# Dividing the attention's numerators inside the attention loop of a two-layer kernel

## What was changed

ScalarE's copy stays. VectorE takes the reciprocal of the whole `num` tile some steps later (for quad 3, in the next group); SyncE moves the reciprocal's denominator rows by four transfers onto the numerator rows of `spread`; GpSimd multiplies `num` by `spread` after the last masking of the next quad; SyncE then stores 16 rows of each 32, by four transfers, into a packed `ctx_rows` of 2 x 128 rows. The order of SyncE's program around the shift changes. VectorE's and GpSimd's group loops are unrolled. The denominators phase, the projection's inverse loads and its product go away; the projection runs over 2 halves of 128 rows in place of 4 groups. The zeros that are written during the attention go out from a tile of half the width, in twice as many transfers.

```diff
+        if e > GS and e % GS == 2 and e // GS >= 2:
+            q, t = steps[e // GS - 2]
+            if t == (q + 1) * SB_PER_QUAD - 1:
+                schedule.append(("inverse", q))
...
+    INVERSE_AT = 2 * GS
...
+                def spread_inverses(j, q):
+                    sp.wait_ge(inv_done, j * QUADS + q + 1)
+                    for m in range(GS):
+                        sp.dma_start(spread[m * 32:m * 32 + HD, q % 2], inv[m * 32 + HD:(m + 1) * 32, q % 2]
+                                     ).then_inc(inv_moved[q % 2], 16)
...
                 def store(j, q):
                     b_, g_ = j // GROUPS, j % GROUPS
-                    sp.wait_ge(num_done, j * QUADS + q + 2)
-                    sp.dma_start(ctx_rows[g_, :, bass.ds(b_ * SEQ + q * SEG, SEG)] if isinstance(j, int) else
...
+                    at = g_ % 2 * GS * HD
+                    sp.wait_ge(scaled, j * QUADS + q + 1)
+                    for m in range(GS):
+                        sp.dma_start(ctx_rows[g_ // 2, at + m * HD:at + (m + 1) * HD, bass.ds(b_ * SEQ + q * SEG, SEG)],
+                                     num[m * 32:m * 32 + HD, q % 2]).then_inc(out_stored[q % 2], 16)
...
                 def run(jm, je, um, ue):
+                    if je:
+                        spread_inverses(je - 1, QUADS - 1)
+                        store(je - 1, QUADS - 1)
+                        if je - 1 + NB < NG:
+                            load(je - 1 + NB, (ue - 1) % NB)
                     if je is not None:
                         for q in range(QUADS - 1):
+                            spread_inverses(je, q)
                             store(je, q)
                     if jm is not None:
                         shift(jm, um)
-                    if je is not None:
-                        store(je, QUADS - 1)
-                        if je + NB < NG:
-                            load(je + NB, ue)
...
+                def scale(j, q):
+                    pool.wait_ge(inv_moved[q % 2], (j * (QUADS // 2) + q // 2 + 1) * 16 * GS)
+                    pool.tensor_tensor(num[:, q % 2], num[:, q % 2], spread[:, q % 2], ALU.mult).then_inc(scaled, 1)
...
                         for n in range(NSTEP):
-                            if steps[n][1] >= steps[n][0] * SB_PER_QUAD:
+                            q, t = steps[n]
+                            if t >= q * SB_PER_QUAD:
                                 future(je, n)
+                            if t == (q + 1) * SB_PER_QUAD - 1 and je * QUADS + q > 0:
+                                scale(je - (q == 0), (q - 1) % QUADS)
...
+                def inverse(j, q):
+                    dve.wait_ge(num_done, j * QUADS + q + 2)
+                    dve.reciprocal(inv[:, q % 2], num[:, q % 2]).then_inc(inv_done, 1)
...
+                def run(jm, je):
+                    for at, (kind, n) in enumerate(order(jm, je)):
+                        if je and at == INVERSE_AT:
+                            inverse(je - 1, QUADS - 1)
...
-def denominators_phase(nc, ctx_rows, inv_rows):
...
                 def load_ctx(n, u):
-                    sp.dma_start(num[u][:], ctx_rows[:, :, bass.ds(n * SEG, SEG)].rearrange("g p n -> p g n")
+                    sp.dma_start(cn[u][:], ctx_rows.rearrange("g p n -> p g n")[:, :, bass.ds(n * SEG, SEG)]
                                  ).then_inc(seg_in[u], 16)
-                    for m in range(GS):
-                        sp.dma_start(inv[u][32 * m:32 * m + 32],
...
-                def scale(n, u, i):
-                    dve.wait_ge(seg_in[u], i * 80 + 80)
-                    dve.tensor_tensor(cn[u][:], num[u][:], inv[u][:], ALU.mult).then_inc(cn_done, 1)
...
-                        for g in range(GROUPS):
+                        for g in range(HALVES):
                             mm = pe.matmul(y_ps[:, u, a // 2, (a % 2) * D:(a % 2 + 1) * D], cn[u][:, g, a * P:(a + 1) * P],
```

More of the change, by code:

```diff
@@ L232, in attention_phase @@
         num = s.sb("num", [P, 2, SEG])
+        inv = s.sb("inv", [P, 2, SEG])
+        spread = s.sb("spread", [P, 2, SEG])
         mx_ps = s.ps("mx_ps", [P, 2, 1024])
@@ L242, in attention_phase @@
         st_filled, exp_done, pv_done = s.sem("st_filled"), s.sem("exp_done"), s.sem("pv_done")
-        num_done, tri_done, exp_seen = s.sem("num_done"), s.sem("tri_done"), s.sem("exp_seen")
+        num_done, tri_done = s.sem("num_done"), s.sem("tri_done")
+        inv_done, scaled, inv_moved = s.sem("inv_done"), s.sem("scaled"), [s.sem("inv_moved0"), s.sem("inv_moved1")]
         out_stored = [s.sem("out_stored0"), s.sem("out_stored1")]
@@ L253, in groups, with unrolled @@
             run(None, NG - 1, None, (NG - 1) % NB)
+        def unrolled(run):
+            for r in range(NG + 1):
+                run(r if r < NG else None, r - 1 if r else None)
         def order(jm, je):
@@ L282, in shift @@
                                  ).then_inc(sh_in[u], 16)
+                def spread_inverses(j, q):
[3 more added lines that the diff above has]
+                                     ).then_inc(inv_moved[q % 2], 16)
                 def store(j, q):
                     b_, g_ = j // GROUPS, j % GROUPS
-                    sp.wait_ge(num_done, j * QUADS + q + 2)
-                    sp.dma_start(ctx_rows[g_, :, bass.ds(b_ * SEQ + q * SEG, SEG)] if isinstance(j, int) else
-                                 ctx_rows[bass.ds(g_, 1), :, bass.ds(b_ * SEQ + q * SEG, SEG)]
-                                 .rearrange("o p n -> (o p) n"), num[:, q % 2]).then_inc(out_stored[q % 2], 16)
+                    at = g_ % 2 * GS * HD
[3 more added lines that the diff above has]
+                                     num[m * 32:m * 32 + HD, q % 2]).then_inc(out_stored[q % 2], 16)
                 load(0, 0)
@@ L300, in run @@
                         shift(jm, um)
-                    if je is not None:
-                        store(je, QUADS - 1)
-                        if je + NB < NG:
-                            load(je + NB, ue)
                 for r in range(NG + 1):
                     run(r if r < NG else None, r - 1 if r else None, r % NB, (r - 1) % NB)
+                spread_inverses(NG - 1, QUADS - 1)
+                store(NG - 1, QUADS - 1)
                 for u in range(2):
-                    sp.wait_ge(out_stored[u], 16 + 16 * NG * QUADS // 2)
+                    sp.wait_ge(out_stored[u], 16 * GS * (1 + NG * QUADS // 2))
             @block.tensor
@@ L386, in _ @@
                 for u in range(2):
-                    act.sem_inc(out_stored[u], 16)
+                    act.sem_inc(out_stored[u], 16 * GS)
                 for u in range(NB):
@@ L403, in norm @@
                     act.wait_ge(pv_done, j * NSTEP + (q + 1) * (q + 2) * SB_PER_QUAD // 2 + 2)
-                    act.wait_ge(out_stored[q % 2], (j * (QUADS // 2) + q // 2) * 16 + 16)
+                    act.wait_ge(out_stored[q % 2], (j * (QUADS // 2) + q // 2) * 16 * GS + 16 * GS)
                     act.activation(num[:, q % 2], acc_ps[:], ACT.Copy).then_inc(num_done, 1)
@@ L423, in future @@
                     pool.wait_ge(exp_done, j * NE + (n + 1) * GS + 1)
-                    pool.sem_inc(exp_seen, 1)
                     block_ = prob[:, r:r + GS, c0:c0 + P]
                     pool.affine_select(block_, block_, [[0, GS], [1, P]], ALU.is_ge, 0.0, 0, -1).then_inc(tri_done, 1)
-                def run(jm, je, um, ue):
+                def scale(j, q):
+                    pool.wait_ge(inv_moved[q % 2], (j * (QUADS // 2) + q // 2 + 1) * 16 * GS)
+                    pool.tensor_tensor(num[:, q % 2], num[:, q % 2], spread[:, q % 2], ALU.mult).then_inc(scaled, 1)
+                def run(jm, je):
                     if je is not None:
                         for n in range(NSTEP):
-                            if steps[n][1] >= steps[n][0] * SB_PER_QUAD:
+                            q, t = steps[n]
+                            if t >= q * SB_PER_QUAD:
                                 future(je, n)
-                groups(pool.Fori, run)
+                            if t == (q + 1) * SB_PER_QUAD - 1 and je * QUADS + q > 0:
+                                scale(je - (q == 0), (q - 1) % QUADS)
+                pool.wait_ge(consts, 3)
+                unrolled(run)
+                scale(NG - 1, QUADS - 1)
             @block.vector
@@ L442, in _ @@
                 dve.memset(mrow[:], 0.0)
+                dve.memset(spread[:], 1.0)
                 dve.memset(mx[:], -3.0e38).then_inc(consts, 3)
@@ L458, in shift @@
                     dve.wait_ge(mx_filled, j * NM + NM)
-                    if not (isinstance(j, int) and j == 0):
+                    if j:
                         dve.wait_ge(sh_out, 16 * j)
@@ L468, in shift, with run @@
                     dve.tensor_tensor(sh[:, 2], sh_rest[:], sh[:, 1], ALU.subtract).then_inc(sh_done, 1)
-                def run(jm, je, um, ue):
-                    for kind, n in order(jm, je):
+                def inverse(j, q):
```

(67 more changed lines are left out.)

## The program it belongs to

```python
q = (x @ wq.T).reshape(b, s, NKV, GS, HD)          # NKV = 4, GS = 4, HD = 16
att = jnp.einsum('bsgmd,btgd->bgmst', q, k) / scale
att = jnp.where(causal, -jnp.inf, att)
att = jax.nn.softmax(att, axis=-1)
ctx = jnp.einsum('bgmst,btgd->bsgmd', att, v).reshape(b, s, DIM)
return ctx @ wo.T                                   # then x = layernorm(x + this)
```

## The kernel as it stood

| what | us |
|---|---|
| attention with its first loads, about | 125 to 1107 |
| denominators, from their load's issue to the next phase's first issue | 1109.58 to 1119.28 |
| output projection, about | 1119 to 1245 |
| the maxima's reductions on VectorE (L452), 704 of 0.978 each | 662.1 |
| one 128x512 float32 product of two tiles on GpSimd (L1870), mean | 1.272 |
| TensorE waiting for L452, from 100 to 860 us, 89 times, 1.1 at most | 44.6 |

### One profiled run, no edit

The page is one execution under the profiler, slowest core; times in us unless marked ns, Lnnn a source line. Parts: engine busy times, 40 slices in busy tenths (PEclk is TensorE's granted clock), DMA queues, the critical chain, the costliest instruction groups (busy, mean ns, idle before and its releaser), DMA issues. The chain is left out here.

```text
span 2973.3 us, 36532 instructions
## 1 busy us (share of the span) xinstructions
PE 2247.6 (76%) x10426; PEld 1003.8 (34%) x10427; DVE 1932.8 (65%) x2199; ACT 1510.4 (51%) x2637; POOL 1094.2 (37%) x957
## 2 busy tenths in 40 slices
PE   7469999899999976619999343567877777777776
PEld 4113333333333215506666211122323233332334
DVE  1578778677777404412222435999999998989992
ACT  3006666666766770102222145666858576766441
POOL 2000101001101100040000328888888888888750
PEclk9559999999999997759999666677888888887778
DMA  6950303303300009751111633244342424251510
GB/s 182 113 239 12 42 10 39 39 8 42 41 8 13 13 15 231 183 181 32 32 32 32 208 111 100 65 121 109 76 127 59 121 57 120 57 146 46 128 43 14
DMA packets 172240, 241.32 MB, mean 81 GB/s; under 512 B 39963, under 2 KB 98811, under 8 KB 171148
## 3 DMA queue, kind: packets, MB, share of 16 engines
q1 hardware_dynamic: 161746, 209.11, 29.9%
q10 hardware_dynamic: 7250, 21.80, 1.9%
q0 software_dynamic: 3072, 8.39, 0.9%
HBM read 171.35 MB, written 67.90 MB: 80 GB/s over the span
## 5 line engine op out<-in xcount | busy, mean ns | idle before, releaser
L452 DVE TENSOR_REDUCE att_mx<-att_mx_ps 128x1 f32<-128x1024 f32 (+5 forms) x704 | 662.1, 978 | 227.4 <-PE att_mx_ps L315 147.5
L399 ACT ACTIVATE att_prob<-att_st_ps 128x512 f32<-128x512 f32 (+3 forms) x1280 | 600.5, 536 | 401.6 <-PE att_st_ps L345 391.7
L1870 POOL TENSOR_TENSOR ssm_h<-ssm_du_s,ssm_b_sb 128x512 f32<-128x512 f32 x512 | 636.8, 1272 | 178.9 <-DVE ssm_hc L1756 115.8
L1746 DVE TENSOR_TENSOR_SCAN ssm_h<-ssm_decay,ssm_carry,ssm_h 128x512 f32<-128x512 f32 x448 | 549.6, 1269 | 50.1 <-POOL ssm_h L1870 36.7
L1627 ACT ACTIVATE ssm_decay<-ssm_delta_s,ssm_a_neg 128x512 f32<-128x512 f32 x512 | 351.1, 688 | 333.8 <-DVE ssm_h L1746 316.8
L328 PE MATMUL att_mx_ps<-att_ka,att_qa 96*128 96x512 bf16 (+3 forms) x1280 | 384.9, 377 | 85.1 <-DVE att_mx L452 48.7
L426 POOL TENSOR_SCALAR_AFFINE_SELECT att_prob<-att_prob 128x512 f32<-128x512 f32 x128 | 81.5, 637 | 942.0 <-ACT att_prob L399 942.0
L345 PE MATMUL att_st_ps<-att_qa,att_ka 99*128 99x512 bf16 (+3 forms) x1280 | 381.4, 354 | 32.7 <-ACT att_prob L399 19.5
L358 PE MATMUL att_acc_ps<-att_prob,att_va 128*32 128x512 f32 (+3 forms) x2560 | 303.2, 543 | 5.0 <-POOL att_prob L426 5.0
L1756 DVE TENSOR_TENSOR ssm_hc<-ssm_h,ssm_c_ps 128x2048 f32<-128x2048 f32 x128 | 289.8, 2264 | 4.2 <-PE ssm_y_ps L1504 3.3
L1530 PE MATMUL ssm_f_ps<-ssm_xT,ssmw_w_in 128*128 128x512 f32 x256 | 156.5, 743 | 107.1 <-ACT ssm_sz L1664 53.4
(11 more groups left out here) (201 smaller groups left out, 2650.1 us busy)
## 6 DMA issues: line engine op xcount, KB each, us to landing
ssm_delta_s<-delta_rows SPq DMA_DIRECT2D x128, 256.0 KB, 4.6
ssm_du_s<-du_rows SPq DMA_DIRECT2D x128, 256.0 KB, 6.5
att_qa<-qk_parts SPq DMA_DIRECT2D x48, 256.0 KB, 9.7
moe_w<-in_ew ACTq DMA_DIRECT2D x1, 8192.0 KB, 23.3
ctx_rows<-att_num SPq DMA_DIRECT2D x32, 256.0 KB, 2.0
wo_num<-ctx_rows SPq DMA_DIRECT2D x8, 1024.0 KB, 9.5
wo_inv<-inv_rows SPq DMA_DIRECT2D x32, 256.0 KB, 11.5
moe_w<-in_ew SPq DMA_DIRECT2D x1, 8192.0 KB, 41.9
```

Of the source, the lines that this page charges most:

```text
L399: act.activation(prob[:, e % PRING, c0:SEG], st_ps[:, e % 3, c0:SEG], ACT.Exp, scale=HD ** -0.5).then_inc(exp_done, 1)
L452: dve.tensor_reduce(mx[:, heads[0]:heads[-1] + 1, i, int(t0 > 0)], src, AX.X, ALU.max).then_inc(mx_read, 1)
L1746: dve.tensor_tensor_scan(h[:, k % RING], decay[:, k % DRING], h[:, k % RING], 0.0 if first else carry[:, k:k + 1], ALU.mult, ALU.add).then ...
L1870: pool.tensor_tensor(h[:, k % RING], du_s[:, c % 2, j], b_sb[:, g], ALU.mult).then_inc(drive_done, 1)
```

## Timing with the edit

The edit cost 3.4% of the run time.

The changed kernel took 3078.22 us (median of 4 runs, 3075.12 to 3085.3) against 2977.54 before: 1.0345 times as long, 95% interval 1.0325 to 1.0365, or 100.7 us slower. The recorded ratios can differ by 0.001 to 0.002 from the quotient of the two medians. The profiled execution took 3077.64 us, its span is 3075.7.

What follows compares the result with a forecast made beforehand. Attention was taken as mostly TensorE-busy (734 of 781 us), the projection as held by transfers (DMA share 0.90). 2977.5 - 43 (projection) + 47 (shift) + 37 (reciprocals) gave about 3018 us, range 2970 to 3055.

Steps and rivals of the forecast that it cites:

- The direction: Whole kernel: slower than 2977.5 us, chance 0.74; within 0.2% 0.06; faster by over 0.2% 0.2.
- the reciprocals: Attention: 32 reciprocals of 3.35 us among the maxima's reductions; TensorE waits 1.3 us each for 28: plus 37 us.
- The lead: Attention: with two PSUM buffers TensorE gets ahead of VectorE by some 2 us before it waits.
- The late shift: Group boundaries: shift behind quad 2's store, which waits for GpSimd's product; seven boundaries of 6.7 us: plus 47 us.
- The projection: Projection: 1.5 MB per segment instead of 3, matmuls halved, some 8 us per segment; 83 us for 126: minus 43.
- The denominators phase: After the attention: phase goes, but last quad's reciprocal, four moves, product and four stores take as long: zero.
- Moves, products, stores and unrolled loops: Attention: moves, products and stores otherwise have a quad's time to spare; the forecast named no unrolled loops.

## Afterwards

### Why the time rose by 101 us and not by 41

The direction was forecast and the size was not: 3018 us with a range up to 3055 was predicted, 3078 was measured.

**The main cause, and the step that failed: the reciprocals.** The prediction held that TensorE, with two PSUM buffers, gets ahead by some 2 us and then waits an estimated 1.3 us for each of 28 reciprocals of 3.35 us, 37 us in all. With the shift sent early, cutting the reciprocals to 16 of 512 columns brought the kernel from 3017.9 to 2909.1 us: they cost 109 us, about 4.0 for each of the 27 that really stand among reductions of maxima (the last group has none). Two things were wrong. First, the wait was too short by one reduction. The lead itself was about right: TensorE went on for 2.02 us after a reciprocal had begun in the stop followed in the trace, for 1.8 to 2.1 us in 21 of the 27 and for 0.9 in the other six, which stand early in a group. But it started again only when VectorE, after the reciprocal, had also reduced one of the full buffers, 0.9 to 1.1 us later. So the stops were 2.19 to 3.29 us long, 2.6 on average, and the waits for VectorE rose from 48.7 to 114.5 us, 2.4 per reciprocal and 66 in all. Second, the term left out the clock. In the stop followed, TensorE stood for 2.19 us and the next eight value matmuls took 1.85 us where they take 1.07 at full clock. Over the attention the same matmuls took 44 us longer, 1.6 per reciprocal; up to the last copy of group 6 the mean granted clock was 0.94 where it was 0.99 with the short reciprocals.

TensorE's clock has two levels, 1.2 and 2.4 GHz, and the value matmuls right behind such a stop and 5 us later (1.85 and 1.07 us) show both. The Trainium skill, "TensorE: Matmul & The Clock Gate", section "Loop structure matters more than you think", says that a long wait for a DMA between matmuls makes the clock fall to half. The trace agrees, 0.61 us in place of 0.38 for a score matmul behind the 8.15 us wait for the shift's transfer. Here 19 of the 27 stops of 2.2 to 3.3 us on a PSUM buffer did it too.

That it is the length of one instruction and not VectorE's load was shown by cutting each reciprocal into four with reductions between them: 2941.0 us in place of 3017.9, with more VectorE work in total; 32 us of the 109 stay. The Trainium skill, "Perfetto Trace Analysis", section "Optimizing Scalar/DVE Operations", says that an engine which is not saturated but causes bubbles on others may be helped by breaking its instructions up; this run agrees, by 77 us.

**The late shift: mechanism right, size near.** The prediction had SyncE send the next group's shift behind a store that waits for GpSimd's product at the group's end, 6.7 us at seven boundaries, 47 us. Sending it before that store took off 60 us, and with the reciprocals short the late shift cost 65. TensorE waited 58.6 us at the seven boundaries, 8.4 at each. In the one followed, 8.15 us long, four store issues took 1.71 us instead of 1.4, and the shift's second transfer reached TensorE 3.5 us after its issue, not 2. The rest, 2 to 7 us, may be the clock behind the wait. Filling the wait with matmuls brought the first scores from 0.61 back to 0.39 us, and the rest of the attention was 10 us shorter, but the boundaries were 7 us longer and the whole time did not move, so its worth in the sum is not shown.

**The projection: right, and larger.** Half the bytes and half the matmuls were to give 43 us; it gave 58. Eight us per segment were assumed; from VectorE's first sum (1291.55) to its eighth (1337.47) it is 6.6 per segment. The stage is no longer held by transfers: the DMA share is 0.58, and TensorE is busy 57 of 70 us. The 15 us beyond the forecast hid part of the miss by luck: with a gain of 43 us the time would have been 75 us above the forecast and not 60.

**The denominators phase: zero, as forecast.** From the last copy to the projection's first issue 13.75 us became 13.6: the phase went, and the last reciprocal, moves, product and stores took its place.

**Moves, products, stores and unrolled loops** were said to have time to spare. They had: with the shift early and the reciprocals short the attention was 4.4 us shorter than before.

Taken together: with the shift early and the reciprocals short the kernel took 2909.1 us, 68 less than before. Of these, 58 us came off in the projection, 4 in the attention and 2 behind its last copy; the other 4 were not looked for. Against them stand 109 us for the reciprocals and 65 for the shift, each put back alone, and 169 for both, not 174; where these 5 us overlap was not looked for either.

### What to carry to other kernels

An instruction put into an engine that frees another's two buffers costs its own length and the next buffer's work, less the lead, and not a share of the engine's idle time. Read the lead from the trace, add the work that has to follow before a buffer is free, and cut long instructions so that this work runs between them. When an added wait stops TensorE, price the matmuls behind it at the lower clock level as well. And where an engine's program is in order, every issue moved ahead of another takes over that one's waits: follow what the moved store waits for before placing a transfer behind it.

### What the runs showed of the hardware that was not expected

A stop of 2.19 us between dense matmuls was followed by the lower clock: eight value matmuls took 1.85 us in place of 1.07. It was not so each time. With the shift early the clock fell behind 19 of 27 stops, behind all 13 of 2.69 us and more and behind 6 of the 14 of 2.19 to 2.36. The longer matmuls cost 44 us beside the 66 us of waiting. VectorE's reciprocal is nearly linear in its columns, 3.34 us for 512, 0.93 for 128 and 0.24 for 16, so four pieces cost only 11 us more over 32 quads than whole ones.
